# Moments and normalised rows of the last batch taken earlier in the next batch's attention

### Which function is being tuned?

```python
# per batch: 16 heads of 8, causal with an ALiBi bias
x = x + attention(layernorm(x), ctx, ctx)
h = layernorm(x)
probs = softmax(h @ gate_w + gate_b)            # 8 experts
top_w, top_idx = top_k(probs, 2)
top_w = top_w / sum(top_w)
out_e = (silu(h @ w1[e]) * (h @ w3[e])) @ w2[e] # 128 -> 512 -> 128
x = x + sum over the two experts of top_w * out_e
```

### Which lines change?

For the middle batches (b = 1 and 2), `mid_sums(b - 1)` with its wait, and `weigh(b - 2)` for b = 2, move on VectorE within group 0: from behind `maxima(0, ...)` and `place_maxima` to ahead of `queries_low`. On ScalarE `normalised(b - 1)` moves from between the two exponentials of group 1 to the end of group 0. The last batch keeps the order that it had in both.

```diff
@@ scalar, sequence @@
                         exponentials(g + 1, 0, n + 1)
                         if not last_one and g == 0:
                             queries_high(b + 1)
-                        if 0 < b < LAST and g == 1:
-                            normalised(b - 1)
                         exponentials(g + 1, 1, n + 1)
-                    if last_one and g == 0:
+                    if b and g == 0:
                         normalised(b - 1)
@@ vector, sequence @@
                     if more[2]:
                         maxima(1, n + 3)
                         split_maxima(n + 3)
-                    if last_one and g == 0:
+                    if b and g == 0:
                         dve.wait_ge(x_mid_ready, 2 * b)
                         mid_sums(b - 1)
+                    if b > 1 and g == 0:
                         weigh(b - 2)
                     if not last_one and g == 0:
                         dve.wait_ge(stacked, GROUPS * (b + 1))
                         queries_low(b + 1)
                     if more[3]:
                         maxima(0, n + 4)
                     if more[2]:
                         place_maxima((g + 2) % GROUPS, n + 3)
-                    if routes and g == 0:
-                        dve.wait_ge(x_mid_ready, 2 * b)
-                        mid_sums(b - 1)
-                        if b > 1:
-                            weigh(b - 2)
                     if routes and g == 1:
                         keep_x(b - 1)
```

### What did one profiled run look like?

How to read it: one execution, slowest core, us unless ns; L and a number is a source line. 1 busy time by engine, 2 the same in 40 slices (tenths; PEclk the granted TensorE clock), 3 DMA queues, 4 the chain that set the end, 5 groups by cost and what they waited for, 6 DMA issues and landing times.

```text
span 188.1 us, 4773 instructions
## 1 busy us (share of the span) xinstructions
PE 173.7 (92%) x1657; PEld 157.6 (84%) x1657; DVE 107.9 (57%) x382; ACT 67.6 (36%) x127; POOL 59.7 (32%) x85
## 2 busy tenths in 40 slices
PE   7797999999999999999999477999999999999970
PEld 7675888988888888988789257999999999999970
DVE  3989646659657795677648576423433433434524
ACT  2361634444552645343640082232232232233100
POOL 1546001026110376301632707243243244234200
PEclk9999999999999999999999999999999999999997
DMA  5310000299999999500110529839799998810164
GB/s 189 92 31 9 24 0 0 65 200 202 154 212 164 222 276 284 176 3 0 48 41 11 156 79 304 320 86 301 239 309 266 296 303 283 290 41 14 31 202 132
DMA packets 28695, 28.47 MB, mean 151 GB/s; under 512 B 2224, under 2 KB 24368, under 8 KB 28672
## 3 DMA queue, kind: packets, MB, share of 16 engines
q1 hardware_dynamic: 27344, 25.26, 53.5%
q0 software_dynamic: 1184, 2.45, 3.7%
q10 hardware_dynamic: 144, 0.46, 0.7%
HBM read 18.98 MB, written 8.78 MB: 148 GB/s over the span
## 4 chain that ended last, share of the span: by engine, by line
PE 69%; DVE 13%; DMA 7%; issue 4%; SPq 3%; POOL 2%; POOLq 0%; DVEq 0%
PE banks L707 19%; PE banks L750 10%; PE banks L539 7%; PE banks L473 7%; PE banks L543 6%; PE banks L541 6%; PE banks L499 5%; PE banks L466 3%; DVE neg_max L1157 3%; PE banks L550 2%; DMA results<-y,xs 2%; DMA y_all<-results 2%; DMA xs<-slots 2%; DMA tokens<-in_x 1%; PE banks L702 1%
## 5 line engine op out<-in xcount | busy, mean ns | idle before, releaser
L707 PE MATMUL banks<-xst,w_up 128*128 128x128 f32 x368 | 47.3, 275 | 0.5 <-ACT xst L922 0.5
L707 PEld LDWEIGHTS banks<-xst,w_up 128*128 128x128 f32 x368 | 44.7, 192 | 0.6 <-issue 0.6
L821 ACT ACTIVATE probs<-banks 128x768 f32<-128x768 f32 x32 | 25.7, 811 | 26.2 <-PE banks L506 26.1
L1439 DVE TENSOR_TENSOR hid<-silu,banks 128x512 f32<-128x512 f32 x23 | 15.8, 688 | 32.9 <-PE banks L707 31.2
L1065 POOL DMA_INDIRECT results<-y,xs x21 | 20.6, 982 | 38.4 <-DVE y L1445 38.4
L539 PE MATMUL banks<-v_nat,probs 128*128 128x128 f32 x128 | 26.3, 287 | 0.0
L543 PE MATMUL banks<-v_nat,probs 128*128 128x128 f32 x128 | 24.8, 275 | 0.0
L541 PE MATMUL banks<-v_nat,probs 128*128 128x128 f32 x128 | 24.7, 275 | 0.0
L1155 DVE TENSOR_REDUCE neg_max<-banks 128x2 f32<-128x256 f32 x32 | 13.5, 423 | 19.4 <-PE banks L491 19.3
L750 PE MATMUL banks<-w_down,hid 128*128 x184 | 24.5, 276 | 0.0
L750 PEld LDWEIGHTS banks<-w_down,hid 128*128 128x128 f32 x184 | 22.4, 192 | 0.3 <-issue 0.2
(11 more groups left out here) (137 smaller groups left out, 245.2 us busy)
## 6 DMA issues: line engine op xcount, KB each, us to landing
w_up<-in_up SPq DMA_DIRECT2D x23, 512.0 KB, 4.6
slots<-pads SPq DMA_DIRECT2D x8, 524.0 KB, 13.0
w_down<-in_L_ffn_w SPq DMA_DIRECT2D x8, 256.0 KB, 5.0
xs<-slots SPq DMA_DIRECT2D x23, 65.5 KB, 3.8
results<-zeros SPq DMA_DIRECT2D x1, 1024.0 KB, 8.6
y_all<-results SPq DMA_DIRECT2D x4, 256.0 KB, 3.8
k_in<-in_ctx SPq DMA_DIRECT2D x4, 128.0 KB, 3.0
token_no<-in_every_token SPq DMA_DIRECT2D x1, 512.0 KB, 5.9
```

Of the source, the lines that this page charges most:

```text
L707: last = nc.tensor.matmul(ps[:, j * P:(j + 1) * P], w_up[t % UP_BUFFERS][:, m * FFN + j * P:m * FFN + (j + 1) * P], xst[t % 2][:], start=T ...
L821: nc.scalar.activation(probs[g % 2][half][:], s2[half][:, :, 0:SCORE_COLS], ACT.Exp)\
L1439: nc.vector.tensor_tensor(hid[t % 2][:], silu[t % 2][:], u_ps[t % 2], ALU.mult)\
```

### How fast was the old version?

| what | value |
|---|---|
| time, median of 3 | 189.85 us (189.59 to 189.86) |
| the profiled execution | 189.86 us, span 188.1 us |
| PE (TensorE matmul) busy | 173.7 us, 92% |
| DVE (VectorE) busy | 107.9 us, 57% |
| ACT (ScalarE) busy | 67.6 us, 36% |
| POOL (GpSimd) busy | 59.7 us, 32% |
| PE's share of the chain that ended last | 69% |

### What did the forecast say?

The tensor engine sets the attention's pace, waiting on VectorE's slackless chain up to the placing of the maxima. 0.93 + 1.48 = 2.41 us, less 0.2, gives 189.85 + 2.2 = 192.05, rounded to 192.1 us, between 191.2 and 192.9.

### What happened to the run time?

The edit cost 1.5% of the run time.

The changed kernel takes 192.78 us (192.47 to 193.02, 4 runs) against 189.86 us (189.59 to 190.47, 4 runs) of the kernel before on the same chip: ratio 1.0146, 95% interval 1.011 to 1.0183, so 2.9 us slower. Its profiled execution took 192.87 us, with a span of 191.1 us against 188.1. Fourteen more executions of the changed kernel, on chips that are not known, took 191.56 to 193.81 us, with a median of 192.84. All times here leave out executions more than 1.5% above the kernel's fastest: one of the changed kernel (583.87 us), 14 of 29 and 6 of 23 of the kernel before on two other chips (up to 197.63 us), and some of the variants'. A ratio given with an interval is estimated from the single runs, and can differ a little from the quotient of two medians.

What follows compares the result with a forecast made beforehand.

Steps and rivals of the forecast that it cites:

- No slack in front of group 1: Attention, second and third batch: placing of the maxima on VectorE ends 0.05 and 0.06 us before the transposes waiting for it.
- The size: Attention: moments delay the second batch 0.93 us, moments with weights the third 1.48; 2.41 us together, before 0.2 off.
- the two terms: VectorE ahead of the placing: moments in the second batch, 0.93 us; moments with weights in the third, 1.48 us.
- the allowance: VectorE's moved steps: 0.2 us taken off, as an estimate, for operations that no longer meet GpSimd's.
- Nothing behind gives it back: Rest of attention and experts: both run at the tensor engine's pace, with no room to give the loss back.
- Nothing behind adds to it: Stages after the delayed groups: the prediction named no further loss there; its sum held only 2.41 us less 0.2.
- ScalarE's part costs nothing: ScalarE, attention: no matmul waited for the normalising before; its earlier wait for GpSimd's root should fit the new gap.
- The other side: Attention: moved steps fill VectorE's GpSimd-held time, earlier normalised rows shorten later groups; about 189.8 us (within 0.2%: chance 0.05).

### Why was the prediction right?

The main cause of the 2.9 us: VectorE's moved steps stand ahead of the placing of the maxima, for which TensorE waits before its next group, and there was no slack. TensorE waits 0.89 us in the second batch and 1.44 us in the third, where before there was none; group 1 starts 0.82 and 1.60 us later after group 0, 2.42 us in all. On another chip, with the keys of the last batch loaded early in both kernels, so that no group waits for them, the change costs 2.51 us (190.07 to 192.58), by the same two waits, 0.90 and 1.43 us. With the three weight steps alone put back behind the placing there, the third batch's wait fell by 0.49 us, to 0.94.

- *No slack in front of group 1* (the placing ended 0.05 to 0.06 us before the transposes that wait for it): held. Of the 1.10 + 1.68 = 2.78 us that the steps put ahead of it took, 2.42 came out as a later start of TensorE.
- *The size: 0.93 us in the second batch and 1.48 in the third, less 0.2 for meetings with GpSimd, 2.2 us in all.* The attention lost 2.42, so the two terms were right in their sum and the allowance was not. In the second batch the moved steps took 1.10 us, 0.17 more, and the low queries gave back 0.27 (0.69 us for 0.96), as they met less of GpSimd's work: 0.82 instead of 0.93. In the third the moved steps took 1.68 us and not 1.48, since one of them took 0.43 us beside GpSimd's work and not 0.16, and only 0.08 was given back: 1.60 instead of 1.48. The allowance had the wrong sign in the batch where most of the work was moved, and the two batches cancelled; that the sum of 2.41 us without it fits the 2.42 is partly luck.
- *Nothing behind gives it back*: held. The delay of 2.24 us at the last batch's transposes (108.20 to 110.44 us) is still there at the last expert matmuls, which start 2.9 us later (178.5 to 181.4).
- *Nothing behind adds to it*: this was silently assumed, and missed 0.57 us in the profiled execution, when TensorE had 1.2 GHz for about 6 us of the last routing. This and the allowance of 0.2 us are most of what the forecast of 192.1 us lacks to the 192.87 us of that execution. The length of the stage goes with the clock and not with the order. With the keys loaded early the kernel before had the low clock there too and needed 13.56 us for it, and the changed kernel 13.62, while the changed kernel with the weight steps put back had the full clock and needed 12.63 (12.60 in the kernel before, 13.17 in the changed one). It isn't shown that the change brings the low clock about, nor excluded: the kernel before had it in one of two traces, and all three traces with every one of VectorE's steps moved and the idle time as it was had it. How often each kernel gets it is not known: of the four timed runs of the changed kernel the one with the highest mean clock, 0.992, was the slowest, 193.02 us. So the share of this term in the measured 2.9 us stays open.
- *ScalarE's part costs nothing*: held in the second batch, where TensorE waited the same 0.89 us with VectorE's part of the change alone. In the changed kernel ScalarE waits 1.31 and 1.53 us for what GpSimd makes of the moments (the inverse root and the shift), and has normalised (46.13 + 0.88 = 47.01 us) before the new transposes, from 46.58 on, are there for it at 47.27. In the third batch the run with VectorE's part alone waited for late keys, so ScalarE's share there is only argued, from these times (69.84 + 0.88 = 70.72, transposes taken up at 71.31) and from VectorE's steps, which follow each other without a wait up to the placing.
- *The other side* (the moved steps fill time in which GpSimd held VectorE up anyway) came true for 0.27 us only, in the second batch.

A forecast from one chip had one more hole. On another chip the kernel before took 192.03 us and VectorE's part alone 192.63 (ratio 1.0012, 0.998 to 1.0043), because there the third batch waits for the last keys: 2.59 us in the kernel before with longer filling of TensorE's idle time behind the attention, 1.52 us with VectorE's part alone. The keys' load is queued behind the fills of the slot table and lands at about 68 us, whatever VectorE does, and group 1 of the third batch starts at 70.69 and 70.55 us in these two. The delays of both batches fall into this wait. On a third chip, with the load ahead of the fills, the kernel before took 190.07 us for 192.42, and the change cost its 2.51 us again.

### What carries over to other kernels?

On an engine that is 57% busy, an order of steps can still be tight: find the step for which the busiest engine waits, and see how long before its taker it ends. Here that was 0.05 us, and of 2.78 us of steps put ahead of it 2.42 us were paid, while the same steps behind it had run in idle time for nothing. What a step brings forward is worth something only if someone waits for it.

Before reading a small difference, look at which wait ends last in each run: a late load that has nothing to do with the change can hide the whole effect on one chip and none of it on the next.

### What did the runs show of the hardware?

- **VectorE beside GpSimd.** A step of 128 x 8 with two inputs took 0.17 us alone and 0.65 us beside GpSimd's 0.7 us additions, the 128 x 256 subtraction of the low queries 0.41 and 0.96. The Trainium skill, "SBUF — State Buffer", section "SBUF: two separate sides", says that the pair of ports that VectorE and GpSimd share is locked for a whole instruction by whoever has it. The trace agrees in size, as the held steps are longer by up to 0.55 us, less than one GpSimd addition. Small steps with one input were longer too: one took 0.43 us beside GpSimd's copying, and 0.16 us in the run with VectorE's part alone, where GpSimd was idle at that moment. So moving steps moves who meets whom: in the second batch it gave back 0.27 us and cost 0.16 (0.33 for 0.17), in the third it cost 0.27 us (0.43 for 0.16).
- **The clock falls behind idle time, but not always at the same place.** Behind 2.8 us of waiting of TensorE in the last routing the granted clock was 1.00 in the kernel before and 0.50 in the changed one. With the keys loaded early it was the other way round: 0.50 in the kernel before and 1.00 in the changed kernel with the weight steps put back, behind the same 2.8 us. From the transposes of the last batch's rows to the second group of matmuls with `w_down` TensorE took 12.60, 12.63 and 13.01 us in the three runs with 1.00 throughout, and 12.83 to 14.22 us in the six where the clock was 0.50 for a part of it. With the idle time filled in the changed kernel, on the second chip, the clock fell to 0.50 only at 118 us. The Trainium skill, "TensorE: Matmul & The Clock Gate", section "Part 1: The HAM clock gate (the "warmup" mystery)", says that the hardware's watching isn't tied to the start of the kernel. The same idle time with both outcomes agrees with it. What decides between them was not settled here.
- **A small load behind large ones.** 128 KB of keys took 9.9 to 11.9 us from issue to landing behind the fills; two loads of the same size ahead of them took 2.1 and 2.3 us. In the kernel before it was issued at 55.0 us and landed at 64.9 on the first chip, in time; on the second, with longer filling of idle time, it was issued at 57.2 and landed at 68.2. On the third chip, issuing it ahead of the fills brought 2.4 us (192.42 to 190.07).
